# The order of group 0's attention stage: V, w2's transposes, scores and K blocks rearranged over four engines

## The diff under test

TensorE: V's first tile moves ahead of w2's transposes and waits for wv's low half by halves; V's second tile and w2's last transposes come ahead of tile 0's scores; K's first half of group 1 moves ahead of the attention output of group 0. ScalarE: wo's high part first, V's copy between w2's copies, the new K block (tile 0, chunk 3), the mixing's high halves ahead of the second exp. VectorE: one K block less, w2's first low part ahead of the K blocks, tile 1's K blocks ahead of the maxima, the mixing's low halves between the two maxima. GpSimd: wo's low halves apart, and Q's second rotation of group 1 ahead of two norms. The rest renumbers the waits on K blocks.

```diff
--- before.py
+++ after.py
@@ -276,8 +276,15 @@
 
         def wait_kbd(eng, g, t, c):
 
-            s = (kbd_v, kbd_p)[c % 2] if g else (kbd_p, kbd_v)[c // 2]
-            eng.wait_ge(s, 4 * g + 2 * t + (c // 2 if g else c % 2) + 1)
+            if g:
+                s, n = (kbd_v, 3) if c % 2 == 0 else (kbd_p, 4)
+                eng.wait_ge(s, n + 4 * (g - 1) + 2 * t + c // 2 + 1)
+            elif c < 2:
+                eng.wait_ge(kbd_p, 2 * t + c + 1)
+            elif (t, c) == (0, 3):
+                eng.wait_ge(kbd_a, 1)
+            else:
+                eng.wait_ge(kbd_v, t + c - 1)
 
         COND, Q, K_, V = 0, 2, 4, 6
         def bank(item):
@@ -360,7 +367,7 @@
         xc_hi = sem("xc_hi")
         rot_shuf, rot_sin, roped = sem("rot_shuf"), sem("rot_sin"), sem("roped")
         rot_v, roped_v = sem("rot_v"), sem("roped_v")
-        kbd_v, kbd_p, scored = sem("kbd_v"), sem("kbd_p"), sem("scored")
+        kbd_v, kbd_p, kbd_a, scored = sem("kbd_v"), sem("kbd_p"), sem("kbd_a"), sem("scored")
         maxed, exped = sem("maxed"), sem("exped")
         mask_ready = sem("mask_ready")
         summed, recip, normed, turned = sem("summed"), sem("recip"), sem("normed"), sem("turned")
@@ -497,13 +504,12 @@
                 wait_full(pool, S_scores(G - 1, 2 * t + 1))
                 pool.memset(kbd[:, t, :, :, :], 0.0).then_inc(kbd_zero, 1)
 
-            def wo_los():
-
-                for h in range(2):
-                    rows = slice(2 * h, 2 * h + 2)
-                    pool.wait_ge(w_hi, W_AT["wo"] + h + 1)
-                    pool.tensor_tensor(WT["wo"][:, 1, rows, :], raw["wo"][:, rows, :],
-                                       WT["wo"][:, 0, rows, :].bitcast(F32), ALU.subtract).then_inc(wo_lo, 1)
+            def wo_half(h):
+
+                rows = slice(2 * h, 2 * h + 2)
+                pool.wait_ge(w_hi, W_AT["wo"] + h + 1)
+                pool.tensor_tensor(WT["wo"][:, 1, rows, :], raw["wo"][:, rows, :],
+                                   WT["wo"][:, 0, rows, :].bitcast(F32), ALU.subtract).then_inc(wo_lo, 1)
 
             def add_rows(g, *cs):
 
@@ -554,17 +560,21 @@
             pool.memset(pbd[:, 0, :, :, :], 0.0).then_inc(pbd_zero, 1)
             for g in range(G):
                 more = g + 1 < G
+                if g == 0:
+                    wo_half(0)
                 if more:
                     norm(g, 0)
                     norm(g, 1)
                 if g == 0:
-                    wo_los()
+                    wo_half(1)
                 if more:
                     rope(g + 1, 0)
+                if g == 0:
+                    rope(1, 1)
                 norm(g, 2)
                 norm(g, 3)
                 if more:
-                    for i in range(1, 4):
+                    for i in range(1 if g else 2, 4):
                         rope(g + 1, i)
                     for t in range(GT):
                         k_blocks(g + 1, t, 1)
@@ -651,6 +661,8 @@
                 wait_free(pe, it)
                 W = WT["wv"]
                 for k in range(KC):
+                    if g == 0 and t == 0 and k % 2 == 0:
+                        wait_w(pe, "wv", k // 2 + 1)
                     last = mm3(bank(it)[:, :], xc[:, 0, k, P * t:P * t + P], xc[:, 1, k, P * t:P * t + P],
                                W[:, 0, k, :], W[:, 1, k, :], k == 0, k == KC - 1)
                 last.then_inc(s_full(it), 1)
@@ -833,15 +845,14 @@
             qk(0, "wq", Q, 1)
             qk(0, "wk", K_, 0)
             qk(0, "wk", K_, 1)
+            v(0, 0)
             pe.wait_ge(d_w["w2b"], 16 * KC)
             for k in range(KC - 1):
                 prep_w2(k)
             prep_b()
-            wait_w(pe, "wv")
-            v(0, 0)
+            v(0, 1)
+            prep_w2(KC - 1)
             scores(0, 0)
-            prep_w2(KC - 1)
-            v(0, 1)
             cond(1, 0)
             cond(1, 1)
             scores(0, 1)
@@ -874,12 +885,12 @@
                     experts_lora(g - 1, 0)
                     experts_lora(g - 1, 1)
                 if g == 0:
+                    qk(1, "wk", K_, 0)
                     pv(0, 0, 0)
                     pv(0, 0, 1)
-                    qk(1, "wk", K_, 0)
+                    qk(1, "wk", K_, 1)
                     pv(0, 0, 2)
                     pv(0, 0, 3)
-                    qk(1, "wk", K_, 1)
                     v(1, 0)
                     pv(0, 1, 0)
                     pv(0, 1, 1)
@@ -1002,6 +1013,15 @@
                 wait_full(sc, it)
                 sc.activation(half_of(0, r), by_half(it), ACT.Copy).then_inc(xc_hi, 1)
 
+            def k_blocks(t, c):
+
+                wait_rope(sc, 0, 2 + c // 2)
+                kv = kr[:, c, P * t:P * t + P].rearrange("p (b s) -> p b s", b=BT)
+                for h in range(HG):
+                    last = sc.activation(kbd[:, t, c, :, T * h:T * h + T], kv, ACT.Copy,
+                                         scale=con("head")[:, h:h + 1])
+                last.then_inc(kbd_a, 1)
+
             def v_out(g, t):
 
                 it = A(g, V + t)
@@ -1107,17 +1127,19 @@
             w_his("wk", raw["wk"], WT["wk"], (d_w["wk"], None))
             w_his("wv", raw["wv"], WT["wv"], (d_w["wv"], None))
             blocks(1)
-            for k in range(KC - 1):
-                turned_hi(prep("w2", k), WT["w2"][:, 0, k, :])
+            w_his("wo", raw["wo"], WT["wo"], (d_w["wo"], None))
+            turned_hi(prep("w2", 0), WT["w2"][:, 0, 0, :])
+            v_out(0, 0)
+            turned_hi(prep("w2", 1), WT["w2"][:, 0, 1, :])
+            turned_hi(prep("w2", 2), WT["w2"][:, 0, 2, :])
+            k_blocks(0, 3)
             turned_hi(prep("b"), bT[:, 0, :])
-            w_his("wo", raw["wo"], WT["wo"], (d_w["wo"], None))
-            v_out(0, 0)
+            v_out(0, 1)
             turned_hi(prep("w2", KC - 1), WT["w2"][:, 0, KC - 1, :])
             exp(0, 0)
-            v_out(0, 1)
-            exp(0, 1)
             cond_hi(1, 0)
             cond_hi(1, 1)
+            exp(0, 1)
             w_his("a", raw_a, aT, (d_w["a"],))
             for g in range(G):
                 more = g + 1 < G
@@ -1458,19 +1480,18 @@
             rope(0, 2)
             w_los("wv", raw["wv"], WT["wv"], 2, (1,))
             rope(0, 3)
+            w2_los(0)
             k_blocks(0, 0, 2)
-            k_blocks(0, 0, 3)
-            w2_los(0)
-            max_shift(0, 0)
-            max_shift(0, 1)
             k_blocks(0, 1, 2)
             k_blocks(0, 1, 3)
+            max_shift(0, 0)
+            cond_lo(1, 0)
+            cond_lo(1, 1)
+            max_shift(0, 1)
             sums(0, 0)
+            w2_los(1)
             sums(0, 1)
-            w2_los(1)
-            cond_lo(1, 0)
             turn(0, 0)
-            cond_lo(1, 1)
             turn(0, 1)
             for g in range(G):
                 more = g + 1 < G
```

## What the kernel has to compute

```python
# x: (32 sequences, 32 tokens, 512); everything float32
def block(x, ...):
    # each sequence's tokens are mixed by a 32x32 matrix picked by index
    xc = einsum('bct,bcd->bdt', x, cond_weights[itok_30])
    q, k, v = heads(xc @ wq.T), heads(xc @ wk.T), heads(xc @ wv.T)   # 32 heads of 16
    q, k = rope(q), rope(k)
    p = softmax(where(causal, q @ k.T / 4, -inf))
    x = x + (p @ v) @ wo.T
    # base product with W plus top-2 gated low-rank experts (8 of rank 16)
    t = x @ W.T + 2 * sum_e gate_e * (x @ A_e.T) @ B_e.T
    # permute channels, 16 blocks 32 -> 128 -> gelu -> 32, unpermute
    return x + unperm(gelu(perm(t) @ up) @ down)
```

## Where the time went without the edit

| what | before |
|---|---|
| time, median of 3 | 218.51 us |
| profiled execution: time; span | 218.23 us; 216.4 us |
| TensorE busy | 202.2 us (93%) |
| VectorE busy | 148.1 us (68%) |
| ScalarE busy | 114.0 us (53%) |
| GpSimd busy | 122.3 us (57%) |
| chain that ended last | PE 77%, DVE 7%, DMA 6%, issue 4%, POOL 2%, ACT 2% |
| granted TensorE clock | full in all slices |

### Its profile

How to read it: one execution, slowest core, us unless ns; L and a number is a source line. 1 busy time by engine, 2 the same in 40 slices (tenths; PEclk the granted TensorE clock), 3 DMA queues, 4 the chain that set the end, 5 groups by cost and what they waited for, 6 DMA issues and landing times.

```text
span 216.4 us, 5966 instructions
## 1 busy us (share of the span) xinstructions
PE 202.2 (93%) x2536; PEld 175.7 (81%) x2536; DVE 148.1 (68%) x283; ACT 114.0 (53%) x189; POOL 122.3 (57%) x96
## 2 busy tenths in 40 slices
PE   3999887889999999999999999999999999798993
PEld 3989865689878989988679899987788987688863
DVE  3349799899577878865655877836769896158223
ACT  2155082592462444439983428279955966633460
POOL 6608996978787201396996201878997435425000
PEclk9999999999999999999999999999999999999999
DMA  6599992220001041000026330000043300134002
GB/s 198 165 300 351 270 358 53 87 90 3 0 3 44 9 120 77 3 2 5 0 26 72 93 109 0 3 0 3 0 52 75 75 5 3 9 43 48 0 3 97
DMA packets 10858, 15.43 MB, mean 71 GB/s; under 512 B 2288, under 2 KB 6544, under 8 KB 10832
## 3 DMA queue, kind: packets, MB, share of 16 engines
q1 hardware_dynamic: 8384, 11.99, 16.8%
q0 software_dynamic: 2160, 3.05, 8.9%
q10 hardware_dynamic: 288, 0.01, 0.1%
HBM read 11.25 MB, written 3.80 MB: 70 GB/s over the span
## 4 chain that ended last, share of the span: by engine, by line
PE 77%; DVE 7%; DMA 6%; issue 4%; POOL 2%; ACT 2%; POOLq 0%
PE ps_A L593 11%; PE ps_A L595 10%; PE ps_A L594 10%; PE ps_F L593 8%; PE ps_F L595 7%; PE ps_F L594 7%; PE ps_S L699 6%; PE ps_F L789 4%; DMA act<-in_L_attn_wk 3%; PE ps_S L804 3%; PE ps_A L625 3%; PE ps_S L677 3%; DVE wvT L1217 2%; PE ps_A L699 1%; DMA ids<-in_ids 1%
## 5 line engine op out<-in xcount | busy, mean ns | idle before, releaser
L974 ACT ACTIVATE pbd<-pr 32x512 f32<-32x512 f32 x56 | 35.2, 629 | 5.8 <-DVE pr L1311 5.1
L535 POOL TENSOR_TENSOR pr<-pr,small 128x512 f32<-128x512 f32 x16 | 17.5, 1108 | 35.5 <-DVE small L1305 35.4
L474 POOL TENSOR_TENSOR rot<-rot,cst 128x512 f32<-128x512 f32 x14 | 19.0, 1355 | 14.9 <-DVE rot L1261 14.8
L515 POOL DMA_INDIRECT out<-y,row_at x12 | 19.8, 1646 | 11.3 <-ACT y L974 8.8
L1062 ACT ACTIVATE act<-ps_F 128x512 f32<-128x512 f32 x32 | 16.5, 604 | 11.2 <-PE ps_F L789 11.2
L1283 DVE TENSOR_TENSOR kbd<-kr,cst 128x512 f32<-128x512 f32 x16 | 20.6, 1313 | 2.4 <-POOL kr L478 2.4
L489 POOL TENSOR_TENSOR kbd<-kr,cst 128x512 f32<-128x512 f32 x16 | 20.1, 1282 | 2.1 <-PE ps_F L602 2.0
L593 PE MATMUL ps_A<-xc,wqT 128*128 128x256 f32 x64 | 18.2, 285 | 1.7 <-DVE xc L1229 1.7
L1018 ACT ACTIVATE pr<-pr 128x512 f32<-128x512 f32 x16 | 10.0, 631 | 16.4 <-DVE pr L1297 16.2
L593 PE MATMUL ps_A<-xc,wkT 128*128 128x256 f32 x64 | 18.4, 288 | 0.2 <-DVE qr L1263 0.2
L594 PE MATMUL ps_A<-xc,wqT 128*128 128x256 f32 x64 | 17.9, 279 | 0.0
(11 more groups left out here) (187 smaller groups left out, 616.7 us busy)
## 6 DMA issues: line engine op xcount, KB each, us to landing
xs<-in_x SPq DMA_DIRECT2D x4, 512.0 KB, 7.0
xt<-in_xT SPq DMA_DIRECT2D x4, 512.0 KB, 3.8
out<-xt SPq DMA_DIRECT2D x3, 512.0 KB, 3.0
pbd<-in_L_attn_wq SPq DMA_DIRECT2D x2, 512.0 KB, 4.3
act<-in_L_attn_wk SPq DMA_DIRECT2D x1, 1024.0 KB, 7.5
act<-in_L_attn_wv SPq DMA_DIRECT2D x1, 1024.0 KB, 10.1
act<-in_L_attn_wo SPq DMA_DIRECT2D x1, 1024.0 KB, 9.4
out<-xt SPq DMA_DIRECT2D x2, 256.0 KB, 2.2
```

Source lines behind the costliest of these rows:

```text
L474: pool.tensor_tensor(rv, rv, con("sin").unsqueeze(1).to_broadcast([P, 2 * N // T, T]), ALU.mult).then_inc(rot_sin, 1)
L515: pool.indirect_dma_start(out=out, out_offset=bass.IndirectOffsetOnAxis(ap=row_at[:, g, c:c + 1], axis=0), in_=y[:, c, :], in_offset=None, ...
L535: pool.tensor_tensor(pr[:, i, :, :], pr[:, i, :, :], mx[:, i, :].unsqueeze(2).to_broadcast([P, NH // 2, T]), ALU.mult).then_inc(normed, 1)
L974: return sc.activation(dst, src, ACT.Copy)
```

## Forecast, written ahead of the run

TensorE was taken to bound the kernel, busy 93% of the span. Delays through VectorE and GpSimd move V of group 1 from 58.2 to 62.0 us; nearly all of this 3.8 us stays, giving 222.0 us, range 219.6 to 223.8.

## Timing with the edit

Slower: a run takes 1.3% more time than it did.

The changed kernel takes 221.19 us (median of 10 runs, 220.6 to 222.42), the kernel before 218.51 us (median of 10, 216.82 to 219.41). The ratio is 1.0133, with a 95% interval of 1.0103 to 1.0162: 2.3 to 3.5 us slower. The profiled execution has a span of 219.2 us instead of 216.4.

The account below looks back on a forecast made before the run.

Parts of the forecast that it names:

- Second maximum of tile 0 behind the mixing's low halves on VectorE: VectorE takes this maximum by 43.0 us; tile 1's scores end near 44.6, Q of group 1 starts 0.3 us later.
- GpSimd's second rotation ahead of two norms: GpSimd turns Q's second half (2.6 us) before two norms (2.06 us); VectorE's next rotation begins at 60.7 instead of 56.75.
- tile 1's scores and Q at full speed: On TensorE before group 1, tile 1's scores take 1.5 us with the mask, ending near 44.6 us.
- VectorE's two K blocks beside GpSimd's: Tile 1's two K blocks on VectorE take 2.86 us instead of 1.40, running to 37.9 us.
- K ahead of the attention products on TensorE: K of group 1 wants Q's first bank at 50.4 us, freed at about 52.2: 1.8 us of idle.
- Nearly all of the 3.8 us stays: V of group 1 starts at 62.0 instead of 58.2 us; TensorE had no later wait to absorb the delay.

## Afterwards

### Why the prediction was right

Forecast was 222.0 us, slower, range 219.6 to 223.8; measured 221.19, against 218.51 before. All times "on the scale of before" below have 1.06 us added: in the profiled execution of the changed kernel VectorE began K's first rotation of group 0 that much earlier, ahead of everything that the change moves on it.

- **The main cause: VectorE and GpSimd reach group 1's third rotation 3.7 us late, and TensorE can't start V of group 1 before that rotation has read the PSUM bank that V needs.** V started 3.67 us late and everything behind took the same time as before (158.2 against 158.4 us). The forecast was 3.8 us, by the same path: 62.0 us, and 61.8 in the trace on the scale of before. Of the 3.67 us, 1.3 hang on the place of tile 0's second maximum and 1.5 on GpSimd's order, both shown by putting that one thing back; 0.9 have not been tested.
- **Second maximum of tile 0 behind the mixing's low halves on VectorE.** Forecast: tile 1's scores wait for it, both engines lose time, and VectorE frees Q's first bank 2.3 us late. It was 2.17 us late, and TensorE waited 4.2 us. With the two maxima taken one right behind the other VectorE's next rotation came 1.27 us and V 1.29 us sooner. The other 0.91 us stayed untested; in the trace they are more idle time of VectorE, 1.83 us of it for w2's last transposes, less the K blocks that it was spared. The forecast had VectorE start tile 1's K blocks behind those transposes as well (35.04 us; 35.15 in the trace on the scale of before), but did not name that wait.
- **GpSimd's second rotation ahead of two norms.** Forecast: the third rotation at 60.7 instead of 56.75 us, 1.6 us more than VectorE's lateness before it (3.95 - 2.34); the trace had 1.53. Putting the norms first again brought V 1.48 us forward; making this swap alone in the kernel before put V 1.46 us back, and that kernel took 220.02 us.
- **The step that missed: tile 1's scores and Q at full speed.** The forecast took 1.5 us for mask and scores and the old rate for Q. The granted clock fell during the 4.2 us wait, to 0.50 in the 3.5 us behind it, which is 1.2 of 2.4 GHz; the score products took 1.96 instead of 1.16 us. So Q began 0.68 us late instead of 0.3, and K waited 0.7 us for Q's bank instead of 1.8, as TensorE itself was later. This cost nothing in the end: with 14 products that nothing reads put into the wait the clock stayed at 1.00, the scores took 1.16 us, K waited 2.25 us instead, and the time was 221.26 us. The Trainium skill, "TensorE: Matmul & The Clock Gate", section "HAM oscillation — how this bites in real kernels", describes the same turn: waits between bursts of products drop the clock, and the next burst starts cold. The trace of the changed kernel agrees, with 0.50 granted from inside the wait into the scores; but not every wait did this: one of 2.67 us, in the kernel before with only GpSimd's order changed, left the clock at 1.00.
- **A term mis-sized: VectorE's two K blocks beside GpSimd's.** 2.86 us was taken, 2.14 measured, against 1.40 for two while GpSimd ran a memset. This brought both maxima about 0.6 us forward. The Trainium skill, "SBUF — State Buffer", section "SBUF: two separate sides", holds that a VectorE operation with two SBUF inputs and a GpSimd one that reads SBUF lock each other out for a whole instruction. The rows agree that both slow down (GpSimd's two took 3.00 us, against 2.04 beside VectorE's maxima). But taking turns would need 1.40 + 2.04 = 3.44 us for the two pairs. They took 3.36 in the kernel before (31.41 to 34.77), and 3.03 here (34.09 to 37.12), so here some of it did overlap, as far as GpSimd's spans, which the profile gives roughly, can tell.
- **K ahead of the attention products on TensorE.** The forecast put a wait behind this order but gave the order no cost. In the change as made it had none of its own, as V waited for its bank either way. Once the two maxima stood together and the norms stood first again it cost 1.3 us: K waited 3.44 us, the clock fell behind that wait, and the work up to V took 9.57 instead of 8.10 us. With the attention products ahead again V came 1.32 us sooner, and the kernel took 218.1 us, not to be told from the kernel before (ratio 1.0016, 0.998 to 1.0051).
- **Nearly all of the 3.8 us stays: true in the traces, not in the times.** V is 3.67 us late and the end 3.86, but the medians differ by 2.7 us. The 1.06 us at the start, where wk lands, would make up for most of that, and the forecast has no such term. It may belong to the change: in all six kernels that carry it the median lies 0.1 to 1.4 us less above that of the kernel before, run alongside, than the trace gives from K's first rotation on, and in the kernel with GpSimd's swap alone 0.2 us more. What would bring it is open. The reason given, that TensorE has no later wait, holds for the stages next to this one only: between 170 and 217 us it waits 1.2 and 0.6 us in both kernels. So the 221.19 us lie inside the range with a loss of the forecast size and, it seems, a gain that it did not see.

The edit did remove waits of TensorE: 2.1 us for K blocks, 1.2 for the mixing's low half, 0.8 for V's copy and 0.7 for w2's rows. Up to Q of group 1 TensorE idled 4.8 us as against 4.7 before: the waits were gathered, all but 0.6 us, into one.

### What to carry to other kernels

Once TensorE's waits in a stage are short, ask which engine frees the buffer that it needs next, and count that engine's idle time: here Q of group 1 began 3.0 us sooner with the two maxima taken together, and only the 1.3 us that VectorE gained itself came through. Before an operation is put ahead of another on a helper engine, look who waits for the one that now comes second: two norms put behind a rotation on GpSimd cost 1.5 us, as VectorE's transposes and the next bank hung on them. And fixes on one chain add up only as far as the next engine's floor, so try them together: two that moved V by 1.3 and 1.5 us alone moved it by 1.4 together, and by 2.75 once TensorE's own order was put right as well.

### What the runs showed of the hardware

- The granted clock need not fall in the wait. Behind K's 3.44 us wait, in the kernel with the maxima together and the norms first, it was 1.00 for the first 1.5 us of work and 0.50 in the 2.7 us after that. The 2.25 us wait of the kernel with idle products, too, was followed by a fall while TensorE was busy: full in the wait, 0.69 on average in the first 1.65 us of work and 0.59 in the 2.9 us after it (stretches of that kernel: start and end, length, then busy time and instructions of TensorE's matmuls and weight loads, VectorE, ScalarE and GpSimd, granted clock, DMA share, GB/s):

```profile
48.60:50.85 2.25, 0.00 (x1) 0.01 (x1) 2.25 (x6) 2.15 (x4) 0.55 (x1) 1.00 0.00 0
50.85:52.50 1.65, 1.65 (x10) 1.65 (x11) 1.58 (x5) 0.00 (x0) 1.57 (x2) 0.69 0.00 0
52.50:55.40 2.90, 2.90 (x18) 2.77 (x17) 1.86 (x5) 0.00 (x0) 1.87 (x3) 0.59 0.02 6
```

- The length of one wait did not tell whether the clock falls. A wait of 2.67 us for w2's rows (kernel before with GpSimd's swap alone) left it at 1.00 throughout. The same 1.70 us wait before tile 1's scores left it at 1.00 in the kernel with the maxima together and the norms first, and was followed by 0.50 in the 3.3 us of work behind it once the attention products stood first too, though up to there the two kernels have the same lists. The score products took 1.16 and 1.96 us.
- Scattered waits of 0.7 to 1.2 us, 4.7 us in all between 25 and 45 us, left the clock at full in the kernel before; 4.2 us in one piece did not.
- VectorE's K block took 0.70 us (1.40 for two) beside a memset of GpSimd's, and 0.92 to 1.43 beside GpSimd's K blocks.
